# A decoder layer on one Trainium2 core: new orders for every engine, ScalarE for sigma's negative part, low-rank factors in two float32r parts

## What was changed

All five lists are new, with the same stages but for these: POOL loses `sigma:0` to `3` and `lora_b:2` to `4`, ScalarE gains `lora_b:0`. In PE's new list scores stand more often beside other scores, `up_w` comes ahead of `max:4.0`, the up stages of batches 0 and 1 stand nearly end to end, and so do most of their down stages. sigma's negative part is max(1 - exp, 0) by ScalarE, and VectorE subtracts it. The low-rank factors are split into two float32r parts, in four terms of 16 rows on 64 partitions; `lora_a` lies where the k and v weights lay, and its load waits for their transposes; the B factor's high part is a ScalarE copy, its low part POOL's in two slices. SyncE issues the pattern rows ahead of `load_dn`. Of the lists, the diff below shows PE's start and its stretch from `dn_w:3` to `pv:7.3`, before and after, and the lines of ScalarE's and SyncE's that bear on the loads.

```diff
 PE_ORDER = """
...
-xT:0@0 wqT:0@0 wkvT:0@1 q:0.0@0 kv:0@1 q:0.1 vT:0@1 xT:1@2 kv:1@2 ksel:0@3 ksel:1@1 ctxT:0@4 ctxT:1@5 qsel:0@6
-qsel:1@0 qsel:2@1 qsel:3@4 qsel:4@0 qsel:5@5 qsel:6@4 qsel:7@0 max:0.0@2 max:0.1@6 max:0.2@4 xwT:0@1 q:1.0@0 xk:0@1
...
-pv:2.1 dn_w:2@3 exp:5.2@0 exp:5.3@4 pv:2.2 dn_w:3@6 max:7.3@0 x1T:1@3 exp:6.0@4 xattnT:3@7 pv:2.3 exp:6.1@0
-cross:1@3 exp:6.2@4 maxT:7@2 spread:2@6 exp:6.3@0 pv:3.0@2 max:8.0@4 x2T:1@3 max:8.1@0 pv:3.1 exp:7.0@4 exp:7.1@6
-max:8.2@0 up:0.0.0@3 exp:7.2@4 up:0.0.1 exp:7.3@6 max:8.3@0 pv:3.2 max:9.0@4 max:9.1@6 pv:3.3 maxT:8@0 x1T:2@1
-max:9.2@4 up:0.1.0@3 spread:3@2 cross:2@1 max:9.3@6 max:10.0@4 up:0.1.1 up:0.2.0@2 up:0.2.1 exp:8.0@6 down:0.0.0@0
-maxT:9@3 exp:8.1@4 up:0.3.0@1 down:0.0.1 max:10.1@2 up:0.3.1 max:10.2@6 down:0.0.2 max:10.3@2 exp:8.2@4 x2T:2@6
-pv:4.0@7 max:11.0@2 exp:8.3@4 x1T:3@1 down:0.0.3 maxT:10@6 exp:9.0@4 exp:9.1@2 down:0.1.0@6 exp:9.2@0 pv:4.1
-cross:3@4 exp:9.3@2 pv:4.2 max:11.1@0 down:0.1.1 max:11.2@2 pv:4.3 max:11.3@0 x2T:3@4 down:0.1.2 spread:4@7
-exp:10.0@2 down:0.1.3 exp:10.1@0 max:12.0@2 maxT:11@7 exp:10.2@4 exp:10.3@0 max:12.1@6 max:12.2@2 pv:5.0@4
-max:12.3@6 max:13.0@0 up:1.0.0@5 exp:11.0@2 up:1.0.1 pv:5.1 maxT:12@2 exp:11.1@6 up:1.1.0@3 exp:11.2@0 up:1.1.1
-up:1.2.0@5 max:13.1@6 pv:5.2 max:13.2@0 up:1.2.1 max:13.3@6 up:1.3.0@2 max:14.0@0 x1T:4@3 up:1.3.1 max:14.1@6
-down:1.0.0@5 maxT:13@3 down:1.0.1 max:14.2@0 down:1.0.2 max:14.3@2 exp:11.3@6 exp:12.0@0 down:1.0.3 max:15.0@6
-exp:12.1@2 pv:5.3 maxT:14@5 exp:12.2@0 exp:12.3@6 max:15.1@2 pv:6.0@5 spread:5@4 max:15.2@0 exp:13.0@2 exp:13.1@6
-cross:4@4 exp:13.2@2 exp:13.3@0 pv:6.1 max:15.3@6 pv:6.2 exp:14.0@2 pv:6.3 maxT:15@6 exp:14.1@0 x2T:4@4 exp:14.2@2
-x1T:5@7 down:1.1.0@5 down:1.1.1 exp:14.3@6 cross:5@4 pv:7.0@0 exp:15.0@2 down:1.1.2 exp:15.1@6 spread:6@1 exp:15.2@2
-pv:7.1 x2T:5@4 exp:15.3@6 pv:7.2 down:1.1.3 up:2.0.0@4 pv:7.3 up:2.0.1 x1T:6@5 spread:7@0 up:2.1.0@1 up:2.1.1
...
+xT:0@0 wqT:0@0 wkvT:0@1 q:0.0@0 q:0.1 kv:0@1 xT:1@2 vT:0@1 q:1.0@2 ksel:0@3 qsel:0@4 qsel:1@5 qsel:2@0 qsel:3@1
+qsel:4@3 mem:0.0@4 qsel:5@5 max:0.0@0 max:0.1@6 ksel:1@4 ctxT:0@5 qsel:6@3 qsel:7@0 max:0.2@4 max:0.3@6 xwT:0@1
+q:1.1 ctxT:1@1 xq:0@0 max:1.0@4 max:1.1@6 xT:2@1 xk:0@0 mem:0.1@3 kv:1@1 max:1.2@6 max:1.3@4 energy:0@3 q:2.0@1
...
+exp:5.0@4 exp:5.1@2 cross:1@1 dn_w:2@6 exp:5.2@4 exp:5.3@2 dn_w:3@7 x2T:1@1 pv:2.2 pv:2.3 max:8.0@2 max:8.1@4
+max:8.2@6 up:0.0.0@1 up:0.0.1 up:0.1.0@0 up:0.1.1 up:0.2.0@2 up:0.2.1 spread:2@1 up:0.3.0@3 up:0.3.1 exp:6.0@0
+exp:6.1@6 max:8.3@4 down:0.0.0@2 down:0.0.1 down:0.0.2 mem:3.0@3 max:9.0@0 exp:6.2@6 max:9.1@4 down:0.0.3
+down:0.1.0@3 down:0.1.1 maxT:8@2 exp:6.3@0 max:9.2@6 down:0.1.2 x1T:2@4 down:0.1.3 exp:7.0@4 max:9.3@6 exp:7.1@0
+cross:2@3 exp:7.2@4 max:10.0@6 pv:3.0@2 pv:3.1 exp:7.3@6 max:10.1@4 max:10.2@0 pv:3.2 pv:3.3 max:10.3@4 exp:8.0@6
+xattnT:3@3 spread:3@2 maxT:9@0 mem:3.1@1 x2T:2@6 exp:8.1@4 exp:8.2@2 max:11.0@0 exp:8.3@6 pv:4.0@4 max:11.1@2
+maxT:10@5 max:11.2@0 exp:9.0@6 x1T:3@5 pv:4.1 max:11.3@6 exp:9.1@2 cross:3@5 max:12.0@0 exp:9.2@2 exp:9.3@6 pv:4.2
+max:12.1@2 max:12.2@0 x2T:3@5 exp:10.0@6 pv:4.3 exp:10.1@2 exp:10.2@6 max:12.3@0 maxT:11@4 up:1.0.0@5 up:1.0.1
+up:1.1.0@0 up:1.1.1 up:1.2.0@4 spread:4@5 up:1.2.1 up:1.3.0@1 up:1.3.1 exp:10.3@6 max:13.0@2 max:13.1@4 down:1.0.0@0
+down:1.0.1 down:1.0.2 maxT:12@1 max:13.2@6 exp:11.0@4 max:13.3@2 down:1.0.3 down:1.1.0@1 exp:11.1@4 exp:11.2@6
+down:1.1.1 down:1.1.2 maxT:13@0 down:1.1.3 max:14.0@6 max:14.1@4 exp:11.3@2 x1T:4@1 pv:5.0@0 exp:12.0@2 max:14.2@6
+pv:5.1 exp:12.1@4 max:14.3@2 exp:12.2@6 pv:5.2 max:15.0@4 exp:12.3@2 max:15.1@6 maxT:14@1 pv:5.3 exp:13.0@4
+max:15.2@2 exp:13.1@6 spread:5@0 exp:13.2@4 max:15.3@2 pv:6.0@1 exp:13.3@6 exp:14.0@4 exp:14.1@2 pv:6.1 maxT:15@6
+cross:4@0 exp:14.2@6 exp:14.3@4 pv:6.2 pv:6.3 pv:7.0@6 exp:15.0@4 exp:15.1@2 x1T:5@7 pv:7.1 exp:15.2@4 exp:15.3@0
+cross:5@7 x2T:4@2 spread:6@3 pv:7.2 pv:7.3 x2T:5@7 spread:7@6 up:2.0.0@7 up:2.0.1 up:2.1.0@6 up:2.1.1 up:2.2.0@2
...
 ACT_ORDER = """
...
+xT:0 wqT:0 wkvT:0 q:0 kv:0 xT:1 mix:0 qmid:0 qexp:0 vT:0 ksel:0 qsel:0 qsel:2 qsel:4 ksel:1 ctxT:0 xwT:0 q:1 qsel:6
+ctxT:1 xq:0 qmid:1 xT:2 xk:0 qexp:1 kv:1 lora_b:0 energy:0 maxT:0 xq:1 q:2 escale:0 maxT:1 xk:1 vT:1 xattnT:0
...
 SP_ORDER = """
...
-load_up:0 load_dn:0 pattern:0 kv:1 maxT:0 q:1 fetch:1 maxT:1 kv:2 q:2 maxT:2 fetch:2 kv:3 maxT:3 q:3 maxT:4 maxT:5
+load_up:0 pattern:0 load_dn:0 maxT:0 kv:1 maxT:1 q:1 fetch:1 maxT:2 maxT:3 kv:2 q:2 kv:3 maxT:4 fetch:2 maxT:5
...
-    LORA_TERM_A = (0, 1, 2, None, 0, 1, 0, None)
-    LORA_TERMS = len(LORA_TERM_A)
+    LORA_TERMS = 4
+    LK = LORA_TERMS * R
...
-        lora_a = sb("lora_a", [P, CC + FC, R], fp32)
-        lora_b_parts = sb("lora_b_parts", [P, F + D], bf16)
-        lora_aT = sb("lora_aT", [P, CC + FC, P], bf16)
+        lora_b_parts = sb("lora_b_parts", [LK, F + D], fp32r)
+        lora_aT = sb("lora_aT", [LK, CC + FC, P], fp32r)
...
+        lora_a = small[:, 512:512 + (CC + FC) * R].rearrange("p (k r) -> p k r", r=R)
...
+                    sp.wait_ge(sems["wkvT_ready"], 2)
...
-                    sp.dma_start(lora_b[:, 0:F], up_b.unsqueeze(0).broadcast_to([LORA_TERMS, R, F]))\
+                    sp.dma_start(lora_b[0:LK, 0:F], up_b.unsqueeze(0).broadcast_to([LORA_TERMS, R, F]))\
...
-                if stage == "sigma":
-                    pool.wait_ge(sems["q_exp"], n + 1)
-                    flat = sigma[:, :, :].rearrange("p c t -> p (c t)")
-                    pool.tensor_scalar(flat, flat, 1.0, -1.0, ALU.min, ALU.add).then_inc(sems["sigma_part"], 1)
...
-                    step(pool.memset(lora_a_parts, 0.0))
-                    first = {part: LORA_TERM_A.index(part) for part in range(3)}
-                    step(pool.tensor_copy(lora_a_parts[:, :, first[0]], lora_a[:, :, :]))
-                    step(pool.tensor_tensor(lora_a[:, :, :], lora_a[:, :, :], lora_a_parts[:, :, first[0]], ALU.subtract))
-                    step(pool.tensor_copy(lora_a_parts[:, :, first[1]], lora_a[:, :, :]))
-                    pool.tensor_tensor(lora_a_parts[:, :, first[2]], lora_a[:, :, :], lora_a_parts[:, :, first[1]],
-                                       ALU.subtract).then_inc(sems["lora_a_split"], 1)
-                    for j, part in enumerate(LORA_TERM_A):
-                        if part is not None and j != first[part]:
-                            pool.tensor_copy(lora_a_parts[:, :, j], lora_a_parts[:, :, first[part]])\
-                                .then_inc(sems["lora_a_split"], 1)
+                    high, low = (lora_a_parts[:, :, k].bitcast(fp32r) for k in range(2))
+                    step(pool.tensor_copy(high, lora_a[:, :, :]))
+                    step(pool.tensor_tensor(low, lora_a[:, :, :], lora_a_parts[:, :, 0], ALU.subtract))
+                    pool.tensor_copy(lora_a_parts[:, :, 2:4], lora_a_parts[:, :, 0:2]).then_inc(sems["lora_a_split"], 1)
                 if stage == "lora_b":
 
-                    cols = slice(n * 256, (n + 1) * 256)
-                    pool.wait_ge(sems["ld_lora_b"], 32)
-                    step(pool.tensor_copy(lora_b_parts[:, cols], lora_b[:, cols]))
-                    step(pool.tensor_tensor(lora_b[64:P, cols], lora_b[64:P, cols], lora_b_parts[64:P, cols],
-                                           ALU.subtract))
-                    step(pool.tensor_copy(lora_b_parts[64:P, cols], lora_b[64:P, cols]))
-                    pool.tensor_tensor(lora_b_parts[96:P, cols], lora_b[96:P, cols], lora_b_parts[96:P, cols],
-                                      ALU.subtract).then_inc(sems["lora_b_split"], 1)
+                    cols = slice(n * 640, (n + 1) * 640)
+                    step(pool.memset(spare[:, :], 0.0))
...
+                    low = lora_b_parts[LK // 2:LK, cols]
+                    pool.tensor_tensor(low, lora_b[LK // 2:LK, cols], low.bitcast(fp32), ALU.subtract)\
+                        .then_inc(sems["lora_b_split"], 1)
...
-                    act.activation(sigma[:, :, :].rearrange("p c t -> p (c t)"), ps, ACT.Exp).then_inc(sems["q_exp"], 1)
+                    flat = sigma[:, :, :].rearrange("p c t -> p (c t)")
+                    act.activation(flat, ps, ACT.Exp).then_inc(sems["q_exp"], 1)
+                    act.wait_ge(sems["q_exp"], n + 1)
+                    act.activation(flat, flat, ACT.Relu, bias=1.0, scale=-1.0).then_inc(sems["sigma_part"], 1)
...
+                if stage == "lora_b":
+                    act.wait_ge(sems["ld_lora_b"], 32)
+                    act.activation(lora_b_parts[:, :], lora_b[0:LK, :], ACT.Copy).then_inc(sems["lora_b_high"], 1)
...
-                    act.activation(to, ps.bitcast(bf16)[:, 0:to.shape[1]], ACT.Copy)\
+                    act.activation(to, ps[0:LK, 0:to.shape[1]], ACT.Copy)\
...
-                        last = pe.transpose(ps.bitcast(bf16)[:, k % 4 * P:(k % 4 + 1) * P],
-                                            lora_a_parts[:, k].rearrange("p n r -> p (n r)"), identb[:, :])
```

(26 more changed lines are left out.)

74 lines of the change are left out of this document (37 added, 37 removed).

## The kernel as it stood

| what | value |
|---|---|
| median of 3 runs | 217.09 us (217.02 to 217.85) |
| the profiled execution | 216.74 us |
| its span, first to last instruction | 214.9 us |
| granted TensorE clock, mean | 0.995 |

### Profiler output for the unedited kernel

One profiled execution on the slowest core, in us unless ns is written; L12 is line 12 of the kernel. 1 busy time (PEld: TensorE's weight loads), 2 busy tenths in 40 slices (PEclk: granted clock), 3 DMA queues, 4 the chain that ended last, 5 costly groups with the idle time before them and its releaser, 6 DMA issues.

```text
span 214.9 us, 4272 instructions
## 1 busy us (share of the span) xinstructions
PE 194.3 (90%) x1416; PEld 117.9 (55%) x1418; DVE 152.1 (71%) x278; ACT 136.1 (63%) x258; POOL 110.2 (51%) x192
## 2 busy tenths in 40 slices
...
GB/s 138 161 184 184 215 120 108 191 182 43 196 170 3 0 2 137 53 5 0 2 3 3 5 1 25 0 5 2 29 2 26 4 1 2 26 3 11 41 0 49
DMA packets 15421, 12.51 MB, mean 58 GB/s; under 512 B 5944, under 2 KB 14440, under 8 KB 15112
## 3 DMA queue, kind: packets, MB, share of 16 engines
...
## 4 chain that ended last, share of the span: by engine, by line
PE 70%; DVE 12%; issue 6%; ACT 5%; POOL 4%; DMA 1%; POOLq 0%; DVEq 0%; ACTq 0%
PE pair L949 13%; PE pair L999 10%; PE pair L986 8%; PE pair L914 7%; PE pair L936 7%; PE pair L756 6%; DVE maxes L1130 4%; PE pair L786 4%; PE pair L971 3%; POOL y_lo L559 2%; PE pair L820 2%; DVE lora_b L1193 2%; PE pair L795 2%; PE pair L883 2%; PE pair L849 2%
## 5 line engine op out<-in xcount | busy, mean ns | idle before, releaser
L1130 DVE TENSOR_REDUCE maxes<-pair 128x4 f32<-128x1024 f32 x64 | 76.8, 1219 | 13.6 <-PE pair L914 13.0
L706 ACT ACTIVATE probs<-pair 128x1024 f32<-128x1024 f32 x64 | 63.3, 1021 | 16.1 <-PE pair L936 15.4
L949 PE MATMUL pair<-probs,V 128*32 128x512 f32 x256 | 34.1, 604 | 0.5 <-ACT probs L706 0.3
L936 PE MATMUL pair<-QT,KT 50*128 50x512 bf16 x128 | 23.6, 382 | 3.1 <-ACT probs L706 1.9
L914 PE MATMUL pair<-KT,QT 48*128 48x256 bf16 x256 | 23.7, 273 | 1.7 <-DVE maxes L1130 1.0
L459 POOL TENSOR_SCALAR rstd<-moments 128x1 f32<-128x1 f32 x24 | 4.6, 192 | 40.0 <-DVE moments L1036 39.3
L999 PE MATMUL pair<-dn_hi,y_hi 128*128 128x256 f32 x64 | 20.0, 312 | 1.2 <-DVE y_lo L1196 1.1
L914 PEld LDWEIGHTS pair<-KT,QT 48*128 48x128 bf16 x256 | 8.5, 94 | 21.7 <-issue 19.2
L986 PE MATMUL pair<-x_hi,up_hi 128*128 128x256 f32 x64 | 19.6, 307 | 0.0
L999 PE MATMUL pair<-dn_lo,y_hi 128*128 128x256 f32 x64 | 18.0, 282 | 0.0
L999 PE MATMUL pair<-dn_hi,y_lo 128*128 128x256 f32 x64 | 18.0, 281 | 0.0
...
## 6 DMA issues: line engine op xcount, KB each, us to landing
...
early<-in_L_ffn_w_up_q SPq DMA_DIRECT2D x1, 1024.0 KB, 6.4
early<-in_L_ffn_w_down_q SPq DMA_DIRECT2D x1, 1024.0 KB, 8.4
...
```

What stands on the lines that cost most here:

```text
L706: act.activation(probs[:, at:at + 2].rearrange("p h c -> p (h c)"), pairs[lead[stage, n] // 2][:, :], ACT.Exp, scale=SCALE)\
L936: last = pe.matmul(ps, KT[rows, b % QRING, 2 * q + j, kt * P:(kt + 1) * P], QT[rows, b % QRING, 2 * q + j, :, t * P:(t + 1) * P], start=Tr ...
L949: last = pe.matmul(ps[strip:strip + VC, :], V[:, b, kt, 4 * hh + 2 * q + j, :], probs[:, (h % RING) * 4 + 2 * j + hh], start=part == 0, st ...
L1130: dve.tensor_reduce(maxes[:, u % 2, :, j, 2 * gp:2 * gp + 2], pair.rearrange("p (h k t) -> p h k t", h=HH, k=2), X, ALU.max)\
```

## Expected

VectorE was taken to bound the kernel up to dn_w:3, PE from there to pv:7.3. Terms -3.4 - 4.1 + 1.1 = -6.4 us took the profiled 216.74 to 210.3, forecast as median 210.7 us; range 203.4 to 216.5.

## Timing with the edit

Run time went down by 5.0%.

The changed kernel takes **206.59 us** (median of 4 runs, 206.14 to 206.67) against 217.38 us of the kernel before on the same chip: ratio 0.950 [0.947, 0.952], 10.8 us less where 6.4 were forecast. The profiled execution took 206.14 us, its span 204.4. Range and sign held; the size did not, and one of the two large terms was right for another reason than the one given.

A forecast was written before the change was run, and what follows sets the result against it.

The forecast's parts named there:

- From dn_w:3 to pv:7.3: Late stretch, PE sets the pace: -4.7 us for switches, -0.6 moved out, +1.2 for ScalarE's backlog, sum -4.1 us.
- the switch: PE loses some 0.09 us changing between scores, V products and whole-array work; 52 fewer late switches save 4.7 us.
- To dn_w:3: Start to the last down-weight product, VectorE setting the pace: 1.0 us less work and a start 2.4 earlier, -3.4 us.
- the better rival: Between 36 and 76 us, freed POOL dissolves PE's idle 7.1 us as weight products come earlier: 203.6 us, chance 0.12.
- Head: Before the first row maximum on VectorE: four moves in the lists make that maximum start 2.4 us earlier.
- Hidden at no cost: Up to dn_w:3, three Relus and the low-rank factor's copy, some 3 us, fit into ScalarE's 21 us free.
- 64-row products: In up_w and dn_w, low-rank products over 64 rows cost 18 switches, 1.6 us, if they act as ksel does.
- Tail: After pv:7.3: chain unchanged, but x2T:5 and half of up:2 land in it, +1.1 us.
- The fallback named there: In the tail, if up:2 and down:2 do not cover the last layer norms, x2T:5 comes late, some 1 us.
- VectorE as the late pace: Rival for the late stretch: VectorE keeps the pace, saved switches come back as PE waits; 215.4 us, chance 0.12.
- Runs outrunning the banks: Slower rival: score runs outrun the four PSUM bank pairs and PE waits, up to 11.4 us: 222.1 us, chance 0.14.
- The late load: Rival: ScalarE waits for the late low-rank B load and PE at max:2.0, 0 to 4 us: up to 214.7, chance 0.08.

The follow-up runs named there:

- e9: The code of before under the new lists: sigma's negative part on POOL, low-rank factors in three bf16 parts; 214.98 us, 0.990 of before.
- e6: The changed kernel with 15 scores of the late stretch put back between products of other groups, 30 switches more; 215.37 us.
- e1: The changed kernel with the low-rank factors on 128 partitions, the lower 64 zero, so their products use the whole array; 203.55 us.
- e5: The changed kernel with the old low-rank factors, three bf16 parts in eight terms; 207.29 us.
- e3: The changed kernel with sigma's negative part on POOL again, each pass ahead of its products with the memory; 209.18 us.
- e2: The changed kernel with SyncE's load_dn ahead of the pattern rows again; 206.40 us.
- e7: The changed kernel with low-rank products over 128 rows and load_dn ahead of the pattern rows; 203.30 us.
- e8: The kernel before with sigma's negative part by ScalarE alone, every list as before; 219.16 us, 1.007 of before.

## Looking back

### Why the prediction was right, and where it was not

- **From dn_w:3 to pv:7.3: -4.1 forecast, -6.8 measured.** The mechanism was right: PE keeps the pace, 77.9 of 78.5 us, and longer runs of scores shorten it; e9 has it without any of the parts, e6 loses it by the runs alone. Two sizes were off. The 1.2 us given back for ScalarE's backlog behind the eight up parts did not come: the late waits of PE are 0.4 us in all, none on ScalarE's y_hi. And the switch was priced too low: with whole-array low-rank products (e1, e5, e9) the stretch is 77.6, so 52 switches and the 0.6 us moved out brought 7.7, or 0.14 us a switch instead of 0.09. PE's idle time in the stretch fell by only half a microsecond (1.1 to 0.6), so most of that excess lies inside what the profile calls busy, and it is the entry of 0.10 us that e6 shows: 17 of the 36 entries from scores into whole-array work are gone, 1.7 us beside the 4.7. The prediction read the starts on both sides of a switch, and not the one behind them.
- **To dn_w:3: -3.4 forecast, 2.4 of it in the head; -5.6 measured, 3.2 in the head; and behind the head for another reason.** I let VectorE set the pace there, because PE's waits named it and ScalarE, and left POOL's relief to a rival of 0.12. Under that step the lists alone should have brought the 1.0 us behind the head; in e9, whose first maximum starts at 21.21 us, they lose 6.0 there. VectorE was itself waiting for POOL in e9, 6.4 us for sigma (in the kernel before it waited for POOL 2.5 us from 23 to 97 us). The relief of POOL under the new lists is worth 9.5 us early (e9 to the changed kernel, the clock's part with it), and either part brings most of it: 6.9 us each (e5, e3 against e9). So what the better rival describes was the main term here: PE's idle time from 36 to 76 us fell by 5.2 of the 7.1 us that it named. It came in place of VectorE's pace and not on top of it, and the new lists depend on it: they put the up weights ahead of max:4.0, where POOL with its old work comes too late (2.0 us at L881 in e9, 3.0 at L884 in e5). That this term came out with the right sign and near its size was in part luck.
- **Head, inside the term above: -2.4 forecast, -3.2 measured**, first maximum at 20.14 us. 0.4 of it is the clock, which rose 0.8 us earlier in this execution than in that of before (last section). Executions of kernels with the same head had their first score at 19.4 to 20.8 (the changed kernel, e1, e2, e5, e6, e7), so 2.4 is within what it does.
- **Hidden at no cost: the three Relus.** Under the new lists no wait of PE over 0.5 us is for ScalarE, and taking the pass back to POOL loses 2.6 us (e3). Under the old lists it is false (e8, where V's copies stand behind the second Relu, and the clock falls behind PE's waits).
- **64-row products: 1.6 us named, 3.0 measured** (e1). They were priced as ksel's switches, two of 0.09 us to a product; a product and its transposes cost 0.38 more.
- **Tail: +1.1 forecast, +1.9 measured.** The fallback named there came: x2T:5, spread:7 and up:2 now follow one another with little between (170.05 to 172.02), with waits of 0.40 us for ScalarE and 0.53 for VectorE.
- **Rivals.** VectorE as the late pace: VectorE is busy 57.4 of 78.5 us there, and e6 moves the time by 8.8 us with VectorE's work and list untouched, so it is not. The Trainium skill's rule ("Perfetto Trace Analysis", "Identifying the Most-Contended Engine") would, by the weight loads that it asks for, still set PE's 59% below VectorE's 73%; the measurement decides against it. Runs outrunning the banks: refuted by the 0.4 us of late waits, and by e6. The late load: its wait came, 1.43 us on ScalarE and 0.5 on PE, and cost about half a us (e2).

The errors had one sign in the two large terms (2.2 and 2.7 us too little), and the tail gave 0.8 back: 4.1 of the 4.2 us between the forecast of -6.4 and the -10.6 of the profiled executions.
